# Top-16 selection for product keys: second removals and the 17th list value left out, threshold guarded

## The chip, the cores and the metric

One core of a Trainium2 chip runs the whole program in one launch. The metric is the device time in microseconds (us) from the start to the end of an execution; the time given is the median of several executions, and lower is better.

## What is computed

Eight sequences of 512 tokens with 128 channels pass through six layers. Two of them, peer_a and peer_b, are product-key expert layers, and the change lies in these alone:

```python
scores_a = jnp.einsum('bthd,hsd->bths', h, keys_a)
scores_b = jnp.einsum('bthd,hsd->bths', h, keys_b)
top_a_s, top_a_i = jax.lax.top_k(scores_a, K)
top_b_s, top_b_i = jax.lax.top_k(scores_b, K)
prod_s = top_a_s[..., :, None] + top_b_s[..., None, :]
...
top_scores, top_pos = jax.lax.top_k(prod_s_flat, K)
top_weights = jax.nn.softmax(top_scores, axis=-1)
weighted_v = jnp.einsum('bthk,bthkd->bthd', top_weights, sel_v)
```

There are 8 heads, 64 keys a side and K = 16. So for each token and head the sixteen largest of 64 x 64 pair sums get a softmax weight, and the expert rows of these pairs are averaged.

## The kernel before, in words

The kernel gathers nothing. For each token and head it finds a threshold that lies between the 16th and the 17th largest pair sum. Then it makes all 4096 pair sums less that threshold with TensorE, takes their exponential, sets what is below 1 to zero (the mask) and multiplies with the whole expert table.

**Mixing.** `peer_stage` (line 937) works on one sequence at a time in 128 slots. In a slot TensorE makes the sums of two heads for 128 pairs and 512 tokens into one of three bank pairs (`sums`, line 1330; it waits until the bank pair is free), ScalarE takes the exponential (line 1472), and one engine masks: VectorE (`D`, line 1228), GpSimd (`P`, a comparison at line 1306 and a product at line 1309) or ScalarE with TensorE (`A`, lines 1487 and 1348). The patterns `MASKERS`, `MASKERS_BUSY` and `MASKERS_LAST` say who masks which slot; the busy one (4 of 16 slots by GpSimd, 5 by `A`, 7 by VectorE) holds in slots 21 to 118. Six slots later TensorE mixes the masked weights with the table (`mix`, line 1353).

**Selection.** During these slots the next sequence's thresholds are found, in four tiles of 128 tokens, which start at slot 21 and every 24 slots after it (`find_tile`, line 1120; its step `at` is run behind the mask of slot 21 + 24 t + `at`). A tile has 16 lists of 64 scores (8 heads, 2 sides), eight at a time in one bank of PSUM, made by `key_scores` (line 1369) once the eight before are used. For each eight lists VectorE takes the 8 largest of each list (MAX8), removes them (line 1114, a value load and a replacement), takes the next 8 and removes these too; a reduction over what is left (line 1159) gives the 17th value. GpSimd then adds the candidate pairs (`candidates`, line 1279): those that can be among the best 17, 52 a head, in seven instructions. On these VectorE again takes 8, removes, takes 8, removes, and reduces for the 17th sum (lines 1165 to 1177). `find_offset` (line 1180) turns the 16th and 17th sums of all four tiles into the threshold, at slot 125; the masks of slots 126 and 127 stand behind it on VectorE.

**Order.** All five engines run their own instruction streams, in program order; semaphores join them. `chain.wait()` holds VectorE until its own earlier counted instructions are done. GpSimd takes a tile's candidates at slots 39 to 42 + 24 t, between its masks, and VectorE waits for them (`cand_ready`) at slot 46 + 24 t. `key_scores` waits for `scores_used`, which the last of the first eight removals signals.

**Sequences.** A stage runs one prologue (selection for sequence 0 alone, no mixing), seven sequences that mix one sequence and select for the next (the middle six in a loop), one that mixes alone with `MASKERS_LAST`, and a short end. So there are two prologues and fourteen sequences with both.

Of the kernel before, what the change touches and what calls it, by code (L numbers as in the profile page):

```python
# [22 lines left out]
P = 128  # L23
# [26 lines left out]
ROW_LEN = [RANKS // (i + 1) for i in range(RANKS)]  # L50
ROW_LENS = sorted(set(ROW_LEN), reverse=True)
CANDS = sum(ROW_LEN)
REACH = 80.0
STEEP = 2.0 ** 64
# [882 lines left out]
def peer_stage(nc, name, x_all, psum, w):  # L937
# [14 lines left out]
    with ExitStack() as ctx:  # L952
# [15 lines left out]
        top = sb("top", [P, LISTS, RANKS])  # L968
# [4 lines left out]
        limit = sb("limit", [P, TILES, PK_HEADS])  # L973
        offset_rest = sb("offset_rest", [P, TILES, PK_HEADS])
# [63 lines left out]
        BACK_BANK, SPLIT_BANK = 0, GROUPS  # L1038

# [43 lines left out]
        def sequence(seq, behind=True, main=True, ahead=True):  # L1083
# [17 lines left out]
            with nc.Block() as block:  # L1101

                @block.vector
                def _(dve):
# [15 lines left out]
                    def find_tile(t, at):  # L1120
# [10 lines left out]
                        def best_of(h, k):  # L1131
                            return best[:, t, h, 8 * k:8 * k + 8]

                        def cand_of(h):
                            return cand[:, h, :]

                        def cand_rest_of(h):
                            return cand_rest[:, h, :]


                        for half in range(2):
                            lists = range(half * HALF, (half + 1) * HALF)
                            if at == HALF_AT[half] + 1:
                                dve.wait_ge(scores_ready, 2 * t + half + 1)
                                if t >= 1 and half == 0:
                                    dve.wait_ge(cand_ready, t)
                                largest(lists, lambda n: top_of(n, 0), score)
                            if at == HALF_AT[half] + 3:
                                chain.wait()
                                without(lists, rest_of, lambda n: top_of(n, 0), score, scores_used)  # L1150
                            if at == HALF_AT[half] + 5:
                                dve.wait_ge(scores_used, 2 * t + half + 1)
                                largest(lists, lambda n: top_of(n, 1), rest_of)
                            if at == HALF_AT[half] + 7:
                                chain.wait()
                                without(lists, rest_of, lambda n: top_of(n, 1), rest_of)
                        if at == 17:
                            chain.wait()
                            nc.vector.tensor_reduce(top[:, :, TOPK], rest[:], AX_X,
                                                    ALU.max).then_inc(top_ready, 1)  # L1160

                        heads = range(PK_HEADS)
                        if at == 25:
                            dve.wait_ge(cand_ready, t + 1)
                            largest(heads, lambda h: best_of(h, 0), cand_of)
# [6 lines left out]
                        if at == 29:  # L1172
                            chain.wait()
                            without(heads, cand_rest_of, lambda h: best_of(h, 1), cand_rest_of)
                        if at == 31:
                            chain.wait()
                            chain.did(nc.vector.tensor_reduce(best[:, t, :, TOPK], cand_rest[:], AX_X,
                                                              ALU.max))

                    def find_offset():  # L1180
# [3 lines left out]
                                                          best[:, :, :, TOPK], ALU.add))  # L1184
                        chain.did(nc.vector.tensor_scalar(limit[:], best[:, :, :, 0], -1.0, REACH,
                                                          ALU.mult, ALU.add))
                        chain.wait()
                        chain.did(nc.vector.scalar_tensor_tensor(offset[:], offset[:], -0.5, limit[:],
# [89 lines left out]
                def _(pool):  # L1278
                    def candidates(t, nth):


                        if nth == 0:
                            pool.wait_ge(top_ready, t + 1)
# [578 lines left out]
```

## Time and profile before

| what | us |
|---|---|
| median of 3 runs | 5757.19 |
| lowest and highest run | 5750.82, 5760.58 |
| profiled execution, first to last instruction | 5753.4 |

The profiled execution is one execution of the same program; its span runs from its first to its last instruction, and what lies around the span is in the runs' times alone. In a busy table a row is one stretch of the span: its length, then the busy time of each engine with its number of instructions, then the granted clock of TensorE as a share of full speed. In a timeline a row is one or several merged instructions: start, duration, engine, line, operation, what it writes and reads, and in brackets the idle time of the engine before it with what ended it. The expert stages fill slices 12 to 24 and 29 to 40 of the 40 that the page shows.

### The profile page before, as it was taken

How to read it: one execution, taken by the hardware profiler on the slowest of the kernel's cores; microseconds unless marked ns; L12 is line 12 of the kernel's file. 1: busy time of each engine (PE TensorE's matmuls, PEld its weight loads, DVE VectorE, ACT ScalarE, POOL GpSimd, SP SyncE). 2: the span in 40 equal slices, each digit the busy share in tenths (PEclk: the TensorE clock that was granted, in tenths of full speed). 3: DMA queues.
4: the chain of work that ended last, by engine and by line, in shares of the span. 5: the costliest groups of instructions: out<-in, count | busy, mean ns of one | idle time of the engine just before them, and what ended most of it. 6: DMA issues, size and time to landing. Idle time of an engine off the chain costs nothing. (4 is left out here: it accounts for less than half of the span.)

```text
span 5753.4 us, 84145 instructions
## 1 busy us (share of the span) xinstructions
PE 4693.8 (82%) x25780; PEld 1883.9 (33%) x25780; DVE 4138.3 (72%) x15948; ACT 3865.4 (67%) x6453; POOL 2392.8 (42%) x1512
## 2 busy tenths in 40 slices
PE   0689999998866888888888978898578888888888
PEld 0455554554531222222222145455222222222221
DVE  7655555555667877778778866676677887787787
ACT  4226565655216888888888856666278888888887
POOL 5110000000114576558557522222155675586564
PEclk9989999999978999999999989999789999999999
DMA  2000000000000000000000000000000000000000
GB/s 58 0 0 1 1 1 1 1 1 1 0 0 1 1 1 1 1 1 1 1 1 1 1 1 2 2 1 1 1 1 1 1 1 1 1 1 1 1 1 15
DMA packets 19427, 16.27 MB, mean 3 GB/s; under 512 B 6592, under 2 KB 17280, under 8 KB 18944
## 3 DMA queue, kind: packets, MB, share of 16 engines
q1 hardware_dynamic: 9840, 7.15, 0.4%
q8 instruction: 236, 3.87, 0.3%
q10 hardware_dynamic: 9104, 3.22, 0.2%
q14 instruction: 247, 2.02, 0.1%
HBM read 8.28 MB, written 2.10 MB: 2 GB/s over the span
## 5 line engine op out<-in xcount | busy, mean ns | idle before, releaser
L1472 ACT ACTIVATE peer_a_weight<-psum 128x1024 f32<-128x1024 f32 x1024 | 993.4, 1032 | 175.3 <-PE psum L1341 169.8
L1472 ACT ACTIVATE peer_b_weight<-psum 128x1024 f32<-128x1024 f32 x1024 | 993.7, 1032 | 173.7 <-PE psum L1341 168.1
L1228 DVE SCALAR_TENSOR_TENSOR peer_a_weight<-psum,peer_a_weight 128x1024 f32<-128x1024 f32 x574 | 686.8, 1217 | 279.1 <-ACT peer_a_weight L1472 276.8
L1228 DVE SCALAR_TENSOR_TENSOR peer_b_weight<-psum,peer_b_weight 128x1024 f32<-128x1024 f32 x574 | 687.0, 1218 | 277.8 <-ACT peer_b_weight L1472 275.4
L1341 PE MATMUL psum<-peer_b_split_t,table 128*128 128x512 bf16 x2048 | 595.0, 392 | 151.3 <-DVE peer_b_weight L1228 97.5
L1341 PE MATMUL psum<-peer_a_split_t,table 128*128 128x512 bf16 x2048 | 593.1, 390 | 153.0 <-DVE peer_a_weight L1228 99.3
L1306 POOL TENSOR_SCALAR peer_a_mask<-peer_a_weight 128x1024 bf16<-128x1024 f32 x184 | 509.6, 2770 | 198.9 <-ACT peer_a_weight L1472 188.1
L1306 POOL TENSOR_SCALAR peer_b_mask<-peer_b_weight 128x1024 bf16<-128x1024 f32 x184 | 509.8, 2771 | 196.9 <-ACT peer_b_weight L1472 186.5
L1363 PE MATMUL psum<-peer_a_weight,w_expert 128*32 128x512 f32 x4096 | 550.3, 612 | 8.4 <-DVE peer_a_weight L1228 7.7
L1363 PE MATMUL psum<-peer_b_weight,w_expert 128*32 128x512 f32 x4096 | 548.8, 611 | 8.4 <-DVE peer_b_weight L1228 7.7
L678 DVE TENSOR_REDUCE att_neg_max<-psum 128x1 f32<-128x128 f32 (+3 forms) x512 | 250.6, 489 | 414.2 <-PE psum L819 413.2
L888 ACT ACTIVATE att_probs<-psum,att_neg_max 128x128 f32<-128x128 f32 (+3 forms) x512 | 271.6, 530 | 329.3 <-DVE att_neg_max L678 328.4
L888 ACT ACTIVATE lat_probs<-psum,lat_neg_max 128x128 f32<-128x128 f32 (+3 forms) x512 | 272.3, 532 | 256.4 <-DVE lat_neg_max L678 246.9
L730 POOL TENSOR_SCALAR lat_query_t<-lat_all_query_t,w_head_rows 128x512 f32<-128x512 f32 x128 | 206.4, 1613 | 506.4 <-PE psum L819 437.0
L1309 POOL TENSOR_TENSOR peer_a_weight<-peer_a_weight,peer_a_mask 128x1024 f32<-128x1024 f32 x184 | 393.3, 2137 | 15.4
L1309 POOL TENSOR_TENSOR peer_b_weight<-peer_b_weight,peer_b_mask 128x1024 f32<-128x1024 f32 x184 | 393.3, 2137 | 15.4
L817 PE MATMUL psum<-lat_key_t,lat_query_t 128*128 128x128 f32 (+3 forms) x1024 | 380.3, 455 | 22.6 <-POOL lat_query_t L730 17.9
L817 PE MATMUL psum<-att_xn_t,att_query_t 128*128 128x128 f32 (+3 forms) x1024 | 389.6, 463 | 6.5 <-ACT att_query_t L867 6.5
L1341 PEld LDWEIGHTS psum<-peer_b_split_t,table 128*128 128x128 bf16 x2048 | 155.0, 99 | 723.0 <-DVE peer_b_weight L1228 312.0
L1341 PEld LDWEIGHTS psum<-peer_a_split_t,table 128*128 128x128 bf16 x2048 | 154.5, 99 | 724.5 <-DVE peer_a_weight L1228 312.1
L678 DVE TENSOR_REDUCE lat_neg_max<-psum 128x1 f32<-128x128 f32 (+3 forms) x512 | 249.8, 488 | 193.9 <-PE psum L819 187.1
L141 POOL TENSOR_TENSOR att_rstd<-att_var_eps,minus_half 128x4 f32<-128x4 f32 x8 | 8.6, 1069 | 797.9 <-DVE att_var_eps L122 797.9
(376 smaller groups left out, 8867.8 us busy)
## 6 DMA issues: line engine op xcount, KB each, us to landing
out<-x_all SPq DMA_DIRECT2D x1, 2048.0 KB, 8.7
w_V<-in_V ACTq DMA_DIRECT2D x1, 512.0 KB, 10.2
w_att_Wv<-in_att_Wv ACTq DMA_DIRECT2D x1, 512.0 KB, 7.8
w_K<-in_K SPq DMA_DIRECT2D x1, 512.0 KB, 5.9
w_expert<-in_expert ACTq DMA_DIRECT2D x1, 512.0 KB, 7.9
w_att_Wo<-in_att_Wo SPq DMA_DIRECT2D x1, 512.0 KB, 8.4
wk_t<-in_att_Wk_t ACTq DMA_DIRECT2D x1, 512.0 KB, 9.5
w_keys_diag<-in_keys_diag SPq DMA_DIRECT2D x1, 512.0 KB, 10.2
```

The source lines that it names most:

```text
L141: nc.gpsimd.tensor_tensor(self.rstd[:], self.var_eps[:], self.half, ALU.pow).then_inc(self.rstd_ready, 1)
L678: nc.vector.reduce_max(neg_max[:, s % RING:s % RING + 1], banks[SCORES[s % DEPTH]][:, 0:width(s)], AX_X, negate=True).then_inc(max_ready, 1)
L730: nc.gpsimd.tensor_scalar(query_t[:, h % 2, :], all_query_t[:, lanes[h // HEADS], :], w["head_rows"][:, h % HEADS:h % HEADS + 1], None, AL ...
L817: nc.tensor.matmul(bank[:, 0:width(s)], query_t[:, h % 2, i * P:(i + 1) * P], key_t[:, lane, 0:width(s)], start=True, stop=False)
L888: nc.scalar.activation(probs[:, s % RING, 0:width(s)], banks[SCORES[s % DEPTH]][:, 0:width(s)], ACT.Exp, bias=neg_max[:, s % RING:s % RING ...
L1228: nc.vector.scalar_tensor_tensor(e, pair_banks(s), 0.0, e, ALU.is_ge, ALU.mult).then_inc(dve_weight, 1)
L1306: nc.gpsimd.tensor_scalar(mask[:], e, 1.0, None, ALU.is_ge).then_inc(pool_mask, 1)
L1309: nc.gpsimd.tensor_tensor(e, e, mask[:], ALU.mult).then_inc(pool_weight, 1)
L1341: last = nc.tensor.matmul(pair_banks(p)[:, k, :], w["table"][:, h + k, c, :], split_t[:, h + k, :], start=True, stop=True)
L1363: last = nc.tensor.matmul(banks[MIX_BANK][32 * k:32 * (k + 1), :], w["expert"][:, c, :], weight[:, p % RING, k % 2, :], start=(c == 0), st ...
L1472: nc.scalar.activation(weight[:, p % RING, :, :], pair_banks(p), ACT.Exp).then_inc(ready, 1)
```

## The change

Each list keeps 16 values. The second removals and both reductions for the 17th values are gone. A list's second maxima now signal GpSimd themselves, sixteen signals a tile. The candidate set is cut to 50 a head, of which the first is the largest of all; the maxima are taken over the other 49, so that two rounds give the 2nd to 17th sums, and the first is copied. The largest candidate that uses a 16th value of either side (the edge) is kept; where the 16th sum does not exceed it, the threshold is set just below the 16th sum instead of between the 16th and the 17th.

```diff
 RANKS = TOPK + 1
-ROW_LEN = [RANKS // (i + 1) for i in range(RANKS)]
+ROW_LEN = [min(RANKS // (i + 1), TOPK) for i in range(TOPK)]
...
+NEAR = 2.0 ** -18
+FAR = -1e30
...
-        top = sb("top", [P, LISTS, RANKS])
+        top = sb("top", [P, LISTS, TOPK])
...
+        LAST_B = TOPK - 1
+        LAST_A = sum(ROW_LEN) - 1
...
-                            return best[:, t, h, 8 * k:8 * k + 8]
+                            return best[:, t, h, 8 * k + 1:8 * k + 9]
...
-                            return cand[:, h, :]
+                            return cand[:, h, 1:]
...
-                            return cand_rest[:, h, :]
+                            return cand_rest[:, h, 1:]
...
                                 dve.wait_ge(scores_used, 2 * t + half + 1)
-                                largest(lists, lambda n: top_of(n, 1), rest_of)
-                            if at == HALF_AT[half] + 7:
-                                chain.wait()
-                                without(lists, rest_of, lambda n: top_of(n, 1), rest_of)
-                        if at == 17:
-                            chain.wait()
-                            nc.vector.tensor_reduce(top[:, :, TOPK], rest[:], AX_X,
-                                                    ALU.max).then_inc(top_ready, 1)
+                                for n in lists:
+                                    nc.vector.max(top_of(n, 1), rest_of(n)).then_inc(top_ready, 1)
...
                             dve.wait_ge(cand_ready, t + 1)
+                            chain.did(nc.vector.tensor_tensor(edge[:, t, :], cand[:, :, LAST_B],
+                                                              cand[:, :, LAST_A], ALU.max))
+                            chain.did(nc.vector.tensor_copy(best[:, t, :, 0], cand[:, :, 0]))
                             largest(heads, lambda h: best_of(h, 0), cand_of)
...
-                        if at == 29:
-                            chain.wait()
-                            without(heads, cand_rest_of, lambda h: best_of(h, 1), cand_rest_of)
-                        if at == 31:
-                            chain.wait()
-                            chain.did(nc.vector.tensor_reduce(best[:, t, :, TOPK], cand_rest[:], AX_X,
-                                                              ALU.max))
...
+                        chain.did(nc.vector.tensor_tensor(inside[:], edge[:], best[:, :, :, TOPK - 1],
+                                                          ALU.is_lt))
+                        chain.did(nc.vector.scalar_tensor_tensor(scale[:], best[:, :, :, TOPK - 1], -1.0,
+                                                                 best[:, :, :, 0], ALU.mult, ALU.max))
...
                         chain.wait()
-                        chain.did(nc.vector.scalar_tensor_tensor(offset[:], offset[:], -0.5, limit[:],
+                        chain.did(nc.vector.scalar_tensor_tensor(scale[:], scale[:], -NEAR,
+                                                                 best[:, :, :, TOPK - 1], ALU.mult,
+                                                                 ALU.add))
+                        chain.wait()
+                        chain.did(nc.vector.scalar_tensor_tensor(scale[:], inside[:], FAR, scale[:],
+                                                                 ALU.mult, ALU.add))
+                        chain.wait()
+                        chain.did(nc.vector.scalar_tensor_tensor(offset[:], offset[:], 0.5, scale[:],
+                                                                 ALU.mult, ALU.max))
+                        chain.wait()
+                        chain.did(nc.vector.scalar_tensor_tensor(offset[:], offset[:], -1.0, limit[:],
                                                                  ALU.mult, ALU.min))
...
-                            pool.wait_ge(top_ready, t + 1)
+                            pool.wait_ge(top_ready, LISTS * (t + 1))
```

## Rows read from the trace of the kernel before

**Rows 1.** The page, busy time of each engine over the span.
```profile
PE 4693.8 (82%) x25780; PEld 1883.9 (33%) x25780; DVE 4138.3 (72%) x15948; ACT 3865.4 (67%) x6453; POOL 2392.8 (42%) x1512
```

**Rows 2.** Busy tables: prologue, stretch, end, last sequence's stretch, sum over the fourteen stretches.
```profile
1666.80:1769.70 102.90, 27.36 (x71) 12.18 (x72) 76.36 (x608) 8.86 (x13) 10.75 (x31) 0.51 0.00 0
2190.40:2330.60 140.20, 122.03 (x666) 29.16 (x665) 115.17 (x581) 123.68 (x135) 121.83 (x77) 1.00 0.00 1
2330.60:2357.00 26.40, 17.20 (x130) 5.64 (x129) 18.22 (x72) 16.04 (x18) 4.68 (x2) 0.96 0.01 2
3180.50:3292.20 111.70, 102.61 (x589) 19.92 (x587) 99.75 (x87) 97.01 (x100) 61.31 (x26) 1.00 0.00 1
...
sum 1967.40, PE 1713.05 PEld 409.41 DVE 1612.59 ACT 1731.44 POOL 1705.23; mean PE 122.36 PEld 29.24 DVE 115.19 ACT 123.67 POOL 121.80
```

**Rows 3.** Waits in 2190.4 to 2330.6 us: who for whom, total, times, longest.
```profile
POOL peer_a_mask L1306 <- ACT peer_a_weight L1472: 13.9, 6, 6.9
...
PE psum L1341 <- DVE peer_a_weight L1228: 8.2, 9, 2.0
...
POOL peer_a_cand L1293 <- DVE peer_a_top L1159: 1.1, 2, 0.7
```

**Rows 4.** Timeline of one burst in that stretch.
```profile
2240.38 2.35 DVE L1228 SCALAR_TENSOR_TENSOR peer_a_weight<-psum,peer_a_weight 128x1024 f32<-128x1024 f32 x2
...
2241.66 1.04 PE L1341 MATMUL psum<-peer_a_split_t,table 128*128 128x512 bf16 x4 [1.06 <-DVE peer_a_weight L1228]
...
2243.41 2.77 POOL L1306 TENSOR_SCALAR peer_a_mask<-peer_a_weight 128x1024 bf16<-128x1024 f32 x1 [1.52 <-ACT peer_a_weight L1472]
```

**Rows 5.** Timeline of the first prologue, tile 0: removals and what follows them.
```profile
1686.24 0.09 DVE L1114 MATCH_VALUE_LOAD peer_a_rest<-peer_a_top,peer_a_rest 128x8 f32 x1
...
1687.81 1.14 DVE L1109 MAX8 peer_a_top<-psum 128x8 f32<-128x64 f32 x8
...
1691.85 0.09 DVE L1114 MATCH_VALUE_LOAD peer_a_rest<-peer_a_top,peer_a_rest 128x8 f32 x1
...
1694.84 1.87 POOL L1293 TENSOR_TENSOR peer_a_cand<-peer_a_top 128x136 f32<-128x136 f32 x7 [13.07 <-DVE peer_a_top L1159]
...
1702.92 0.09 DVE L1114 MATCH_VALUE_LOAD peer_a_cand_rest<-peer_a_best,peer_a_cand_rest 128x8 f32 x1
...
1704.39 1.10 DVE L1109 MAX8 peer_a_top<-peer_a_rest 128x8 f32<-128x64 f32 x8
```

**Rows 6.** Timeline of the end of a sequence: threshold, last masks, last mix.
```profile
2341.42 0.60 PE L1341 MATMUL psum<-peer_a_split_t,table 128*128 128x512 bf16 x2 [0.98 <-DVE peer_a_weight L1228]
...
2342.41 0.57 DVE L1177 TENSOR_REDUCE peer_a_best<-peer_a_cand_rest 128x8 f32<-128x416 f32 x1
...
2343.02 0.22 DVE L1183 TENSOR_TENSOR peer_a_offset<-peer_a_best 128x32 f32<-128x32 f32 x1
...
2343.15 0.18 DVE L1185 TENSOR_SCALAR peer_a_limit<-peer_a_best 128x32 f32<-128x32 f32 x1
2343.37 0.19 DVE L1188 SCALAR_TENSOR_TENSOR peer_a_offset<-peer_a_offset,peer_a_limit 128x32 f32<-128x32 f32 x1
...
2346.97 1.06 PE L1363 MATMUL psum<-peer_a_weight,w_expert 128*32 128x512 f32 x8 [1.10 <-DVE peer_a_weight L1228]
```

**Rows 7.** Timeline of TensorE in the first prologue: scores of the second eight lists.
```profile
1685.12 2.08 PE L1375 MATMUL psum<-w_keys_diag,peer_a_h_t 128*128 128x512 f32 x2 [2.96 <-DVE peer_a_rest L1114]
```

**Rows 8.** Groups of instructions: the second removals on the lists, busy us and mean ns.
```profile
L1114 DVE MATCH_REPLACE8 peer_a_rest<-peer_a_top,peer_a_rest 128x64 f32<-128x64 f32 x512 | 100.5, 209 | 0.0
...
L1114 DVE MATCH_VALUE_LOAD peer_a_rest<-peer_a_top,peer_a_rest 128x8 f32 x512 | 42.1, 82 | 1.0
```

**Rows 9.** Timeline of the stretch: candidates of tile 0, and a GpSimd mask's product.
```profile
2225.43 1.21 POOL L1293 TENSOR_TENSOR peer_a_cand<-peer_a_top 128x40 f32<-128x40 f32 x5
...
2227.43 1.00 DVE L1109 MAX8 peer_a_best<-peer_a_cand 128x8 f32<-128x52 f32 x8
...
2229.46 2.14 POOL L1309 TENSOR_TENSOR peer_a_weight<-peer_a_weight,peer_a_mask 128x1024 f32<-128x1024 f32 x1
```

More of the change, by code:

```diff
@@ L973, in peer_stage @@
         limit = sb("limit", [P, TILES, PK_HEADS])
+        edge = sb("edge", [P, TILES, PK_HEADS])
+        inside = sb("inside", [P, TILES, PK_HEADS])
+        scale = sb("scale", [P, TILES, PK_HEADS])
         offset_rest = sb("offset_rest", [P, TILES, PK_HEADS])
```

## The prediction, made before the change was run

> **What bounds the kernel now.** I read the page first. No engine carries the whole span: TensorE is busy 82% of it, VectorE 72%, ScalarE 67% [rows 1], so an answer must come from the stages that the change touches. These are the two expert stages, peer_a and peer_b, which run the same code. Each has a prologue that only prepares sequence 0, seven sequences that both mix and prepare the next one, and one that only mixes. So there are 2 prologues and 14 full sequences to price.
>
> The busy table [rows 2] shows three different places. In the **prologue** (102.9 us) VectorE works 76.4 us and every other engine little; there the selection is the path itself. In the **selection stretch** of a full sequence (slots 21 to 118) TensorE is busy 122.0 of 140.2 us, ScalarE 123.7, GpSimd 121.8 and VectorE 115.2: four engines near 85%, none full. The one shown stands for all: the fourteen together take 1967.4 us, 140.5 on average. In the **end of a sequence** (slots 119 to 127 and the turn, 26.4 us) nothing is full.
>
> The wait table of the stretch [rows 3] says who is late. TensorE's score-sum matmuls stand idle 8.2 us for VectorE's masks, in 9 pieces. GpSimd's masks wait 13.9 us for exponentials, of which 6.9 are the one wait ahead of its first mask, and its candidate sums 1.1 us for VectorE: 8.1 us in all. These are two ends of one chain, which the timeline shows link by link [rows 4]: VectorE is inside a run of list work and reaches two due masks only at 2240.38; TensorE gets its bank back and starts at 2241.66 after 1.06 us of idling, and GpSimd, which needs the exponential behind it, at 2243.41 after 1.52. That run consisted of second removals and a reduction, which the change takes out. So the reader should see bursts on VectorE that hold up a pipeline of three bank pairs, and a GpSimd that is idle little more than when they do.
>
> **Part 1, the prologue.** Here durations are taken from start to start. The second removals of the first eight lists take 1687.81 - 1686.24 = 1.57 us. Those of the other eight together with the reduction for the 17th value take 1694.84 - 1691.85 = 2.99 us, up to the start of GpSimd's candidate sums, which then start right behind the second maxima. The second removals on the candidates take 1704.39 - 1702.92 = 1.47 [rows 5], and their reduction 2343.02 - 2342.41 = 0.61 [rows 6]. That is 6.64 us a tile and 26.6 us for four tiles.
>
> Against that stand three costs. Two small instructions per tile, the edge maximum and the copy of the best sum, are not in the trace; the nearest rows are the threshold instructions, 0.13 us to the next one without a wait and 0.22 with one [rows 6]. They need no wait between them, so 0.26 a tile, 1.0 us; ends 0.5 (one of them in the shadow of its neighbour) and 1.8. The threshold gets five more instructions, two without and three with a wait of their own: 2 x 0.13 + 3 x 0.22 = 0.92 us (ends 0.65 and 1.1, all of them without or with a wait). Third, a new wait: the next eight lists' scores are only made once the first removals are done, and that matmul pair takes 1685.12 + 2.08 = 1687.20 [rows 7] at a granted clock of 0.51, the lower of the two levels, 1.2 GHz [rows 2]. Today the second removals cover it; without them VectorE is there at 1686.24, so 0.96 us stand open in tile 0. In the later tiles the candidate work of the tile before lies between and covers it; if it did not, 4 x 0.96 = 3.8. Net 26.6 - 1.0 - 0.9 - 1.0 = 23.7 us, for two stages **47 us** (ends 2 x (26.6 - 1.8 - 1.1 - 3.8) = 40 and 2 x (26.6 - 0.5 - 0.65 - 0.96) = 49). Shorter lists (49 against 52 elements) and 128 against 136 sums in GpSimd's first candidate row are left at nothing: a few nanoseconds each.
>
> A rule bears on this price. Instructions on VectorE start before their predecessor ends in these rows: a load of 82 ns and a replacement of 209 ns [rows 8] make a pair every 0.20 us (1.57 / 8). The Trainium skill (VectorE: DVE Perf Modes, section The DRAIN you can't avoid) says that the next operation does not start until the pipe is empty, and adds that one that nothing holds starts earlier. By the first half of that the sixteen removals of a tile would be worth 16 x (0.209 + 0.082) = 4.66 us where start to start gives 2 x 1.57 = 3.14, and the two prologues 12 us more, 5607 in all. The trace bears out the second half for these back-to-back pairs, so I use start to start.
>
> **Part 2, the stretch.** The VectorE work taken out is the same, 6.6 us a tile less 0.3, but it counts only as far as something waits for it. Two bounds come out alike [rows 2, 3]: TensorE without its waits for VectorE takes 140.2 - 8.2 = 132.0 us, GpSimd without its own 140.2 - 8.1 = 132.1. GpSimd's masks are not shortened, and nothing else feeds it. So the stretch gives between 0 and 8.1 us per sequence. That TensorE can run so dense is shown by the last sequence, which selects nothing: 102.6 of 111.7 us busy, 92% [rows 2]; 122.0 / 0.92 is 132.6. But there GpSimd is half idle; here both would be at 92%, and the first removals and both rounds of maxima stay and still come in bursts. I take **5.5 us**, two thirds of the bound, nearer to it because the waits shown hang on removed work. Fourteen times: 77 us (ends 0 and 113). GpSimd is late next.
>
> The queues: GpSimd's wait for the lists now counts sixteen signals instead of one, given three slots earlier; behind it in GpSimd's order stand the masks of the following slots, and none is moved. SyncE and the DMA queues get nothing. VectorE's wait for the candidates stays where it was, with its masks queued behind; today the candidates end at 2225.43 + 1.21 = 2226.64 and VectorE comes at 2227.43 [rows 9], 0.8 us to spare.
>
> **Part 3, the end of a sequence.** Two masks wait behind the last candidate work and the threshold [rows 6]. TensorE idles 0.98 us for a mask at 2341.42 and 1.10 us before the final mix at 2346.97. Removed: 1.47 + 0.61 = 2.08. Added: 0.92. VectorE reaches the last masks 1.16 us sooner; I take 1.0 for the sequence, so **14 us** for fourteen (ends -0.9 each, the added part alone, and +2.1).
>
> **Sum.** 47 + 77 + 14 = 138 us. The profiled execution spans 5753.4 us; the median of the runs is 5757.2, 3.8 above that span. So 5753.4 - 138 + 3.8 = **5619 us**.
>
> **The rivals.** *GpSimd takes the bound over at once*: the stretch gives 1 us and the tail 1, since GpSimd has only 8.1 us of idling in 140 and both it and TensorE would need over nine tenths. For it: four engines near 85% with nothing to buffer more than a few slots. Against: each large idle piece is tied to a removed burst. Time 5757 - 47 - 14 x 2 = 5682. *It gives more than the bound*: TensorE's other waits, on ScalarE's part of the masking, shrink as well and the tail gives its 2.1: 47 + 14 x (8.1 + 2.1) = 190, 5567. Against it: GpSimd's masks cannot go faster. *Slower*: VectorE is held at the candidates. With GpSimd full, its candidates for a tile come behind one more mask, 4.9 us (2.77 + 2.14) [rows 4, 9] later than now; VectorE, standing there with 0.8 us to spare, would hold its masks up to 4.1 us, four times a sequence. It decides from the point where the waits lengthen the stretch by over (47 + 14) / 14 = 4.4 us per sequence, 1.1 per tile; at 2 us per tile the time is 5757 - 61 + 112 = 5808. Against it: a mask held back holds TensorE back too, and then GpSimd catches up. *It does not do what it says*: the first MAX round behind a removal waits for something that the second removal hid, as the scores do in tile 0, everywhere; then the prologue shrinks to its low end and the stretch gives nothing, 5757 - 40 = 5717.
>
> **How the numbers follow.** Forecast 0.66; its own range 5578 (49 + 113 + 14 x 1.2 us) to 5689 (40 + 14 x 2 + 0). GpSimd at once 0.20, more than the bound 0.05, not what it says 0.04, all three faster; slower 0.03; nothing measurable 0.02, for the prologue would have to give nothing, against a path with VectorE alone on it. For 8 in 10 the range runs from 5574 to 5694, which takes in the forecast's own range and the rival at 5682. What a measurement can tell from no change is 0.2%, 11.5 us. Faster 0.95, same 0.02, slower 0.03.
>
> **What would show it.** The prologue from first norm to first sums should fall from 102.9 to about 79 us. The stretch should read 134 to 136 us, with TensorE's waits for masks under 3 us, GpSimd's waits behind its first mask under 3, and VectorE about 90 busy. GpSimd busy unchanged, its share of the stretch over 0.89. VectorE waiting for candidates inside the stretch, where none is listed now, would be the rival; a stretch still at 140 with VectorE idle would show that the bursts were not what held it. A prologue over 84 us would make part 1 wrong.

## The result and the profile after

The changed kernel takes 5610.09 us (median of 4 runs, 5608.91 to 5614.95) against 5756.58 for the kernel before in the same comparison; the ratio is 0.9751, with a 95% interval of 0.9737 to 0.9764. The forecast was 5619. The profiled execution spans 5608.2 us, 145.2 less than before. The page's busy times of the changed kernel, to be read against [rows 1]:

```profile
PE 4653.0 (83%) x25516; PEld 1878.7 (33%) x25780; DVE 3770.0 (67%) x12956; ACT 3864.3 (69%) x6453; POOL 2387.0 (43%) x1512
```

VectorE has lost 2992 instructions and 368 us. Less than half of that reached the end. The busy table of the changed kernel (first prologue, one stretch, one end, and the sum over the fourteen stretches) shows where, beside [rows 2]:

```profile
1667.60:1746.10 78.50, 27.18 (x70) 12.08 (x71) 51.21 (x421) 8.86 (x13) 10.50 (x31) 0.51 0.00 1
2153.20:2287.70 134.50, 120.40 (x653) 28.82 (x665) 93.38 (x404) 123.75 (x135) 120.96 (x74) 1.00 0.00 1
2287.70:2313.30 25.60, 17.14 (x128) 5.83 (x130) 17.30 (x62) 16.28 (x18) 5.49 (x5) 0.94 0.01 3
...
sum 1882.20, PE 1685.43 PEld 403.40 DVE 1307.04 ACT 1732.11 POOL 1693.03; mean PE 120.39 PEld 28.81 DVE 93.36 ACT 123.72 POOL 120.93
```

Prologues: 102.9 to 78.5, and 24.1 in peer_b, 48.5 us together. Stretches: 1967.4 - 1882.2 = 85.2 us, 6.1 each. Ends: the fourteen, taken from the start of the sums in slot 119 to the next sequence's first, lose 12.2 us in all. Together that is 145.9 us, for 145.2 less of span; slots 0 to 20 stayed within 1 us in all. TensorE's x653 against x666 before is a matter of missing records in the trace, so its busy time here reads some 2 us low.

The wait table of that stretch answers to [rows 3]:

```profile
POOL peer_a_mask L1317 <- ACT peer_a_weight L1483: 10.1, 7, 6.9
...
PE psum L1359 <- ACT peer_a_below L1498: 8.4, 15, 0.9
...
PE psum L1352 <- DVE peer_a_weight L1239: 3.1, 7, 0.8
```

In these tables TensorE's waits for VectorE's masks fell from 8.2 to 3.1 us and the longest from 2.0 to 0.8; GpSimd's behind its first mask from 7.0 to 3.2. Its wait for list maxima is gone. No row shows TensorE waiting for GpSimd. The middle row becomes important below: TensorE's own part of the masking, behind ScalarE, is as late as before.

About 1 us of the 3.1 is no waiting: where the first matmul of a pair is not recorded, its time counts as idle. In the first sequence other records are missing. Its stretch is as long, and its wait table (1773.8 to 1908.2 us) reads less:

```profile
1773.80:1908.20 134.40, 120.49 (x654) 28.82 (x665) 93.31 (x404) 123.72 (x135) 120.95 (x74) 1.00 0.00 1
```
```profile
PE psum L1352 <- DVE peer_a_weight L1239: 2.1, 5, 0.6
```

So the waits are about 2 us, 6 less than before, whose trace has all records. That is the whole 6.1 us that the stretch lost.

The timeline of the changed kernel in the first prologue (answers to [rows 5, 7]) and at the end of the sequence ([rows 6]):

```profile
1685.82 1.11 DVE L1161 MAX8 peer_a_top<-peer_a_rest 128x8 f32<-128x64 f32 x8
1685.84 2.08 PE L1386 MATMUL psum<-w_keys_diag,peer_a_h_t 128*128 128x512 f32 x2 [2.96 <-DVE peer_a_rest L1121]
1687.95 1.15 DVE L1116 MAX8 peer_a_top<-psum 128x8 f32<-128x64 f32 x8 [1.02 <-PE psum L1386]
...
1693.89 0.17 DVE L1166 TENSOR_TENSOR peer_a_edge<-peer_a_cand 128x8 f32<-128x8 f32 x1 [1.92 <-POOL peer_a_cand L1304]
1693.98 0.17 DVE L1168 COPY peer_a_best<-peer_a_cand 128x8 f32<-128x8 f32 x1
1694.05 0.98 DVE L1116 MAX8 peer_a_best<-peer_a_cand 128x8 f32<-128x49 f32 x8
...
2298.62 0.20 DVE L1180 TENSOR_TENSOR peer_a_offset<-peer_a_best 128x32 f32<-128x32 f32 x1
...
2299.90 0.19 DVE L1199 SCALAR_TENSOR_TENSOR peer_a_offset<-peer_a_offset,peer_a_limit 128x32 f32<-128x32 f32 x1
...
2301.09 2.35 DVE L1239 SCALAR_TENSOR_TENSOR peer_a_weight<-psum,peer_a_weight 128x1024 f32<-128x1024 f32 x2
...
2303.49 1.07 PE L1374 MATMUL psum<-peer_a_weight,w_expert 128*32 128x512 f32 x8 [1.33 <-DVE peer_a_weight L1239]
```

The new wait for scores is the 1.02 us at 1687.95. Edge and copy take 1694.05 - 1693.89 = 0.16 us. The threshold from its first instruction to the last offset takes 1.28 us, where it took 0.35, and the last mix still waits for the masks behind it.

### The profile page after: what moved, and what is told of

The parts are those of the page before. It is cut to its first block and busy times, and to the rows that moved or that the text cites. A ratio compares the mean times of both kernels' runs of the same rounds, so it can differ in the third digit from the quotient of the medians.

```text
span 5608.2 us, 80889 instructions
## 1 busy us (share of the span) xinstructions
PE 4653.0 (83%) x25516; PEld 1878.7 (33%) x25780; DVE 3770.0 (67%) x12956; ACT 3864.3 (69%) x6453; POOL 2387.0 (43%) x1512
## 5 line engine op out<-in xcount | busy, mean ns | idle before, releaser
L1352 PE MATMUL psum<-peer_b_split_t,table 128*128 128x512 bf16 x1923 | 566.1, 390 | 123.0 <-DVE peer_b_weight L1239 58.3
L1352 PE MATMUL psum<-peer_a_split_t,table 128*128 128x512 bf16 x1923 | 567.9, 391 | 119.1 <-DVE peer_a_weight L1239 56.1
L1320 POOL TENSOR_TENSOR peer_b_weight<-peer_b_weight,peer_b_mask 128x1024 f32<-128x1024 f32 x184 | 393.2, 2137 | 15.3
L1320 POOL TENSOR_TENSOR peer_a_weight<-peer_a_weight,peer_a_mask 128x1024 f32<-128x1024 f32 x184 | 393.2, 2137 | 15.3
## 6 DMA issues: line engine op xcount, KB each, us to landing
w_V<-in_V ACTq DMA_DIRECT2D x1, 512.0 KB, 10.5
```

Source lines behind the costliest of these rows:

```text
L1320: nc.gpsimd.tensor_tensor(e, e, mask[:], ALU.mult).then_inc(pool_weight, 1)
L1352: last = nc.tensor.matmul(pair_banks(p)[:, k, :], w["table"][:, h + k, c, :], split_t[:, h + k, :], start=True, stop=True)
```

## The experiments

All stand on the changed kernel but for one, which says so. One table holds what is read of each; the text behind it then goes by what was asked. The columns are the time (median, or the single run of e1, e2, e4, e5, e8, e12 and e13), the first prologue, one full stretch of peer_a, in it the time TensorE waited for VectorE's masks, the stretch less these waits, and VectorE's and GpSimd's busy time. The traces of the changed kernel, e1, e2, e3 and e4 lack about thirteen matmul records a stretch, so their waits read about 1 us too long and their rest as much too short; the other traces lack none. For a comparison with those, e5's row stands best for the changed kernel: its stretch differs by 0.2 us.

| kernel | time | prologue | stretch | waits | rest | VectorE | GpSimd |
|---|---|---|---|---|---|---|---|
| before | 5756.6 | 102.9 | 140.2 | 8.2 | 132.0 | 115.2 | 121.8 |
| changed | 5610.1 | 78.5 | 134.5 | 3.1 | 131.4 | 93.4 | 121.0 |
| e1 lists again | 5667.2 | 86.6 | 137.1 | 5.6 | 131.5 | 109.7 | 121.8 |
| e2 lists, other steps | 5663.2 | 88.0 | 136.4 | 4.8 | 131.6 | 109.6 | 120.8 |
| e4 candidates again | 5690.6 | 86.2 | 135.9 | 4.6 | 131.3 | 98.9 | 121.0 |
| e5 no guard | 5596.3 | 77.4 | 134.3 | 2.0 | 132.3 | 93.2 | 121.0 |
| e3 GpSimd less | 5631.6 | 78.7 | 135.8 | 4.5 | 131.3 | 99.2 | 92.2 |
| e8 TensorE more | 5710.0 | 86.6 | 139.6 | 1.6 | 138.0 | 93.6 | 121.0 |
| e9 fewer `A` | 5657.1 | 78.7 | 136.6 | 9.8 | 126.8 | 100.5 | 120.1 |
| e10 lag two | 6038.3 | 78.5 | 161.6 | 0.6 | 161.0 | 93.0 | 122.7 |
| e6 24-slot pattern | 5580.1 | 78.6 | 133.2 | 3.7 | 129.5 | 105.1 | 106.8 |
| e12 before, 24-slot | 5731.5 | 102.7 | 139.4 | 8.8 | 130.6 | 127.8 | 107.1 |
| e13 turned by 12 | 5756.1 | 78.7 | 143.8 | 12.1 | 131.7 | 105.0 | 104.4 |
| e14 one more `P` | 5901.1 | 78.6 | 150.0 | 12.6 | 137.4 | 103.2 | 121.0 |

### What each removed part was worth

**e1** puts the second removals on the lists and the reduction back, into the steps where they stood; nothing reads what they leave (added work only).

```diff
+                        for half, again in ((0, 7), (1, 16)):
+                            if at == again:
+                                dve.wait_ge(top_ready, LISTS * t + HALF * (half + 1))
+                                without(range(half * HALF, (half + 1) * HALF), rest_of,
+                                        lambda n: top_of(n, 1), rest_of)
+                        if at == 17:
+                            chain.wait()
+                            chain.did(nc.vector.tensor_reduce(unused[:], rest[:], AX_X, ALU.max))
```

> The changed kernel with the second removals on the lists and the reduction over what is left put back at their old steps (7, 16 and 17 of a tile); nothing reads what they make, and GpSimd no longer waits for them. Theory (bursts in front of due masks): the selection stretch, 134.45 us on average after the change and 140.5 before, goes back up by more than half of the 6.1, to 138 or more, with TensorE's waits for masks up from 3.1 to over 6 us. The prologue, 78.5 us, rises by 8 to 12 (in part under the wait for scores and under GpSimd's candidates). Total about 5610 + 20 + 14 x 4 = 5686. Rival (the candidates' second removals held the pipeline, not the lists'): the stretch stays within 1 us of 134.4, total about 5630.

**e2** adds the same, but in steps in which VectorE has little other selection work: 19 and 21 for the halves, 23 for the reduction.

```diff
+                        for half, again in ((0, 19), (1, 21)):
...
+                        if at == 23:
```

> The same work put back as in e1_lists_again, with the same instructions on VectorE, but at steps 19, 21 and 23 of a tile, where no other selection step of VectorE falls. Theory (it is where the work stands in front of masks, not VectorE's sum): the stretch stays under 136 us and TensorE's waits for masks under 4.5. Rival (VectorE's busy sum sets the pace): the stretch as in e1_lists_again, 138 or more. Prologue up by up to 4.4 us a tile less GpSimd's 1.9, so 10 to 18 us in 78.5. Total by the theory about 5610 + 2 x 14 + 14 x 1 = 5652.

**e4** puts back the second removals on the candidates and their reduction, unread too.

```diff
+                        if at == 29:
+                            chain.wait()
+                            without(heads, cand_rest_of, lambda h: best_of(h, 1), cand_rest_of)
+                        if at == 31:
+                            chain.wait()
+                            chain.did(nc.vector.tensor_reduce(unused[:, 0:PK_HEADS], cand_rest[:, :, 1:],
+                                                              AX_X, ALU.max))
```

> The changed kernel with the second removals on the candidates and the reduction of what is left put back at their old steps (29 and 31 of a tile); nothing reads what they make. Theory: the stretch rises by what e1_lists_again does not bring, 2 to 4 us, to 136.5 to 138.5, as steps 29 and 31 stand in the same slots as the next tile's 5 and 7; the end of a sequence rises from 25.5 by 1 to 2 us, since the same two masks stand behind it; the prologue by 4 x 2.1 = 8.3 us. Total about 5610 + 17 + 14 x (3 + 1.5) = 5690. Rival (only the lists' removals held the pipeline): stretch within 1 us of 134.4, total about 5645.

The wait tables of the stretch, e1, e2 and e4 in turn:

```profile
PE psum L1361 <- DVE peer_a_weight L1248: 5.6, 9, 0.8
...
PE psum L1361 <- DVE peer_a_weight L1248: 4.8, 9, 0.9
...
PE psum L1360 <- DVE peer_a_weight L1247: 4.6, 7, 2.2
```

Against the changed kernel, e1 costs 8.1 us in the prologue and 2.6 in the stretch, and nothing at the end. e2 costs 9.5 and 1.9. e4 costs 7.7 in the prologue, 1.4 in this stretch (in six of the fourteen 2.9, where it reads 137.3 to 137.5; 2.1 on average) and about 2 us in each end. In all three the rest column stays at 131.3 to 131.6 while the waits column moves, so what the removals cost in the stretch is TensorE's wait for masks behind them. It is less than expected: e1 stayed under its 138, and e4's average at the lower end of its range. The two parts together, 4.7 us, do not make up the 6.1 that the change gave; both put back at once was not tried. The same work in quiet steps (e2) cost 0.7 us less per stretch than in its old place (e1). At 136.4 us and 4.8 of waits e2 met neither its theory (under 136 and 4.5) nor its rival (138): for this work, position mattered little. VectorE's 16 us more per stretch become 1.9 to 2.6 us on the path.

**e5** leaves out the guard: the edge, and the threshold's instructions that use it. It computes the threshold without the case that the guard is for, so it gives the guard's price and is no kernel to use.

```diff
-                            chain.did(nc.vector.tensor_tensor(edge[:, t, :], cand[:, :, LAST_B],
-                                                              cand[:, :, LAST_A], ALU.max))
...
-                        chain.did(nc.vector.scalar_tensor_tensor(offset[:], offset[:], -1.0, limit[:],
+                        chain.did(nc.vector.scalar_tensor_tensor(offset[:], offset[:], -0.5, limit[:],
```

> The changed kernel without the added guard: no edge maximum, and the threshold from four instructions fewer waits as before (half of the 16th and 17th sums, clipped by the limit); the case that the guard is for is left out. It prices the added part. Theory: per prologue 0.1 us for each of four tiles (edge) and 1.0 for the threshold, so the prologue falls from 78.5 to about 77.2; the end of a sequence falls by 1.0 in fourteen sequences; the stretch by 0.1 or nothing. Total about 5610 - 3 - 14 = 5593. Rival (the threshold stands in the shadow of TensorE's last mixes): prologue as said, end unchanged, total 5607.

The wait table of its stretch, from a trace with all records (x666):

```profile
PE psum L1336 <- DVE peer_a_weight L1223: 2.0, 5, 0.6
```

It saves 13.8 us: about 1 us a prologue and 0.85 us an end (mean of fourteen), so the threshold's 0.93 us stand on the path almost whole there. The stretch gains only 0.2.

### Who is late next: GpSimd or TensorE

**e3** moves one mask of 16 from GpSimd to VectorE (`P` to `D`).

```diff
-MASKERS_BUSY = "PADAPDADPADDPDAD"
+MASKERS_BUSY = "PADAPDADDADDPDAD"
```

> The changed kernel with one of GpSimd's four masks in 16 slots given to VectorE in the selection stretch (3 GpSimd, 5 ScalarE, 8 VectorE); all results as before. Theory (after the change GpSimd is what is late next, 120.9 of 134.4 us busy): the stretch falls below 131, towards TensorE's 120.4 plus its 8.4 for ScalarE's masking, so 129 to 131, total 5610 - 14 x 4.5 = 5547. Rival (TensorE with ScalarE's masking sets the pace already, or VectorE's bursts still do): the stretch stays at 134 or rises, total 5605 to 5640.

The same stretch of e3, in the busy table and in the wait table:

```profile
2157.20:2293.00 135.80, 121.18 (x652) 28.20 (x664) 99.16 (x410) 124.04 (x135) 92.21 (x64) 1.00 0.00 1
```
```profile
POOL peer_a_mask L1317 <- ACT peer_a_weight L1483: 35.3, 10, 5.8
...
PE psum L1352 <- DVE peer_a_weight L1239: 4.5, 7, 1.5
```

GpSimd has 28.8 us less to do and now idles 35.3 us for exponentials. The stretch became 1.3 us longer, by TensorE's 1.4 us more of waiting for VectorE; the time is 0.9778 of before (0.9762 to 0.9794), not the changed kernel's 0.9751. The theory failed and the rival held: GpSimd did not hold the changed kernel's stretch. VectorE's extra mask alone could hide a gain, but then the rest column would have fallen, and it stayed.

**e8** loads TensorE instead: each score matmul is issued twice, eight more per stretch.

```diff
+                        nc.tensor.matmul(banks[SIDE_BANK], h_t[:, t * P:(t + 1) * P],
+                                         w["keys_diag"][:, half * BANK:(half + 1) * BANK], start=True,
+                                         stop=True)
```

> The changed kernel with each matmul pair of key scores made twice into the same bank; nothing else changes. In the stretch that is eight more of about 1.0 us on TensorE alone. New theory (TensorE sets the pace of the stretch): it rises by 6 to 8.5 us, to 140.5 to 143. Rivals (GpSimd, or VectorE's bursts, set it, and TensorE, 120.4 of 134.4 busy, has 14 us free): it rises by under 3. The prologue rises by 8 to 11 us, as there the scores are waited for at the lower clock. Total by the theory 5610 + 20 + 14 x 7.5 = 5735.

The busy table of e8, and two rows of its timeline, an added pair and what follows it:

```profile
2176.10:2315.70 139.60, 128.86 (x681) 32.17 (x680) 93.64 (x404) 123.61 (x135) 120.97 (x74) 1.00 0.00 1
```
```profile
2178.80 1.02 PE L1389 MATMUL psum<-w_keys_diag,peer_a_h_t 128*128 128x512 f32 x2
2179.65 1.03 PE L1352 MATMUL psum<-peer_a_split_t,table 128*128 128x512 bf16 x4
```

The stretch went up by 5.1 us though VectorE and GpSimd do what they did; against e5 it is 5.3. TensorE is busy 6.6 us longer than in e5 (128.9 against 122.3), so an added pair takes 0.82 us, not the 1.0 of the expectation; from start to start these rows show 0.85. TensorE's waits for VectorE are 0.4 us shorter than e5's (1.6 against 2.0) and those for ScalarE's part 0.9 (7.3 against 8.2). So 6.6 us were added, these waits took up 1.3, and four fifths reached the time. The theory had 6 to 8.5 us for its dearer pairs; it is nearer than the rival (under 3). Of GpSimd's 28.8 us nothing reached the time.

**e9** takes work from TensorE: one `A` mask of 16, in the pattern's second slot, goes to VectorE.

```diff
-MASKERS_BUSY = "PADAPDADPADDPDAD"
+MASKERS_BUSY = "PDDAPDADPADDPDAD"
```

> The changed kernel with one of ScalarE's five masks in 16 slots given to VectorE in the selection stretch (4 GpSimd, 4 ScalarE, 8 VectorE); results as before. New theory (TensorE sets the pace): 6 fewer lowerings take 6 x 0.88 = 5.3 us off TensorE, 7 us more work on VectorE brings 1 to 3 us of waits, as in e3_pool_three: the stretch reads 130 to 132.5 and the total 5550 to 5580. Rival (VectorE's masks set the pace, as e3_pool_three showed them to cost 1.4 us): the stretch rises to 135.5 or more, total over 5620.

```profile
PE psum L1352 <- DVE peer_a_weight L1239: 9.8, 9, 1.5
```

The rest column fell by 5.5 us against e5's, as it should with fewer `A` (5.3 expected). But the waits for VectorE's masks, in the wait table of its stretch, rose from about 2 us to 9.8, and the total is 47 us above the changed kernel: the rival's outcome. The stretch shown ran at a granted clock of 1.00; eight of the fourteen ran at 0.99 and took 138.0 us. What TensorE saves, VectorE takes back as lateness when the masks stand badly.

**e10** asks whether TensorE's other wait, 8.4 us for ScalarE's part of the `A` masks, can be taken off by issuing that pass a slot later.

```diff
-        LOWER_LAG = 1
+        LOWER_LAG = 2
```

> In the changed kernel TensorE's extra score pass for a mask made by ScalarE is issued two slots behind instead of one, so that it need not wait 8.4 us per stretch for ScalarE's intermediate result. Theory (TensorE's issue sets the pace of the stretch, every wait of it adds): that wait falls below 3 us, the stretch to 129 to 131 us, the total to 5540 to 5565. Rival (the three bank pairs bind: the wait is only renamed): TensorE waits as long or longer for the exponential that now comes a slot later, the stretch is 134 us or more and the total 5605 or above.

The wait table of e10's stretch, and two rows of its timeline:

```profile
PE psum L1352 <- ACT peer_a_weight L1483: 38.7, 30, 2.0
...
PE psum L1352 <- DVE peer_a_weight L1239: 0.6, 1, 0.6
```
```profile
2294.27 0.59 PE L1359 MATMUL psum<-peer_a_below,w_minus_ident_bf 128*128 128x512 bf16 x2
2296.46 0.61 PE L1352 MATMUL psum<-peer_a_split_t,table 128*128 128x512 bf16 x2 [1.60 <-ACT peer_a_weight L1483]
```

The old wait is gone from the table, and a worse one stands there. With three bank pairs the sums of slot s need the pair of slot s - 3. The pass for that slot now ends just ahead of them (2294.27), its exponential only then, and TensorE idles 1.60 us. Thirty such waits make 38.7 us; the rest of 161.0 less these is 122.3, near e5's 132.3 less its 8.2 for ScalarE's part, 124.1. The theory was wrong about the gain and the rival right in kind, though at 27 us a stretch instead of about none.

### Where the masks stand

**e6** uses a pattern of 24 slots, which is a tile's period, so that each tile meets the same masks at the same steps: 5 `P`, 6 `A` and 13 `D`, against 6, 7.5 and 10.5 of 24. The expectation counts 5 `A` and 14 `D`, which is not what the pattern holds.

```diff
-MASKERS_BUSY = "PADAPDADPADDPDAD"
+MASKERS_BUSY = "DPADAPDADDPDADPDDADPDDDA"
...
-                return pattern[p % len(pattern)]
+                return pattern[(p - FIRST_TILE if busy else p) % len(pattern)]
```

> The changed kernel with a pattern of 24 slots, one tile long and fixed to the tile's steps, in the selection stretch: 5 masks by GpSimd, 5 by ScalarE with TensorE, 14 by VectorE, with VectorE's masks kept out of the slots with much list work; results as before. New theory (TensorE sets the pace; each mask by ScalarE costs it 0.6 us of lowering and some 0.28 us of waiting, each of its waits for VectorE comes on top): 20 instead of 30 such masks in the stretch take 8.8 us off TensorE's 131.4 and its waits for VectorE stay between 2 and 6, so the stretch reads 125 to 129 and the total 5480 to 5535. Rival (VectorE's bursts set it): 15 more masks on VectorE are 18 us more work there, 111 in all, and the stretch stays over 133, total over 5590.

The busy table of its stretch:

```profile
2152.30:2285.50 133.20, 120.67 (x655) 27.53 (x653) 105.06 (x415) 119.53 (x129) 106.81 (x70) 1.00 0.00 1
```

It is faster than both kernels: 5580.06 us, ratio to before 0.9691 (0.9675 to 0.9708). The stretch reached 133.2, short of what was expected, and the total stayed between theory and rival. Part of the shortfall is the miscount: ScalarE's instructions (x129 against x135) show six fewer `A` masks, not ten, which at the expectation's 0.88 us are worth 5.3, not 8.8. VectorE does 11.7 us more in this stretch than in the changed kernel, and TensorE waits for it 3.7 us, against about 2.

**e12** is the kernel *before* with this pattern and nothing else.

> The kernel before, with the 24-slot pattern of masks that made the changed kernel faster by 30 us. Theory (the pattern spends VectorE time that the change freed, and VectorE's lateness is what TensorE waits for): VectorE goes from 115 to about 127 us busy per stretch, TensorE's waits for its masks from 8 to 11 to 15 us, the stretch to 142 to 147 us, the total to 5780 to 5850. Rival (the pattern is simply better placed, independent of the removals): the stretch falls by 1 us as it did in the changed kernel, total 5725 to 5745.

The busy table of its stretch:

```profile
2190.00:2329.40 139.40, 121.42 (x654) 27.53 (x652) 127.81 (x592) 119.61 (x129) 107.14 (x70) 1.00 0.00 1
```

Here the theory failed and the rival held. VectorE is the busiest of all engines, 127.8 of 139.4 us, and yet the time fell to 5731.5. The pattern gives about 1 us a stretch with the change and without it, and the change gives about 6 with either pattern. The two add; the pattern does not spend what the change freed.

**e13** turns the same 24 slots by half a period.

```diff
-MASKERS_BUSY = "DPADAPDADDPDADPDDADPDDDA"
+MASKERS_BUSY = "ADPDDADPDDDADPADAPDADDPD"
```

> The changed kernel with the same 24-slot pattern turned by 12 slots: the same number of masks on each engine (to within one or two at the edges), but the run of masks away from VectorE now lies where VectorE has little selection work. Theory (VectorE's masks inside its selection runs are what TensorE waits for, so position decides): waits for VectorE 5 to 9 us against 3.7, stretch 135 to 139 us, total 5605 to 5660. Rival (only the mix of engines counts): stretch 133 to 134 us, total 5575 to 5592.

```profile
POOL peer_a_mask L1317 <- ACT peer_a_weight L1483: 37.2, 12, 5.5
...
PE psum L1352 <- DVE peer_a_weight L1239: 12.1, 14, 2.6
```

The wait table of e13: the same mix of engines, 12.1 us of waits for VectorE instead of 3.7, and a stretch 10.6 us longer (the expectation had been 2 to 6). This stretch ran at a granted clock of 0.98; the eight at 1.00 are as long, and there the waits read 15.3. Where the masks stand thus undoes the whole change: 5756.1 against 5752.9 for before in the same comparison.

**e14** gives GpSimd one mask more of 24, in step 21, so that it is as busy as in the changed kernel.

```diff
-MASKERS_BUSY = "DPADAPDADDPDADPDDADPDDDA"
+MASKERS_BUSY = "DPADAPDADDPDADPDDADPDPDA"
```

> The changed kernel with the 24-slot pattern and one more mask of each 24 moved from VectorE to GpSimd: GpSimd about as busy as in the changed kernel (121 us per stretch), VectorE about 95, ScalarE's masks as in the 24-slot pattern. Theory (TensorE's issue sets the pace, waits on VectorE add to it): waits for VectorE 2 to 3 us, stretch 131.5 to 132.7 us, total 5555 to 5575. Rival (GpSimd at nine tenths holds the stretch): stretch 133.5 us or more and total above 5583, with TensorE waiting for GpSimd.

It is slower than the kernel before, ratio 1.0254 (1.0237 to 1.0271), far beyond the theory. The rival's bounds hold (133.5 us or more, over 5583), but not its mechanism: TensorE's waits are for VectorE, and VectorE's for GpSimd. (VectorE reads 103.2 us busy, not 95: one mask of 24 is four a stretch at some 1.2 us, which leaves about 100, and the edge instruction takes 0.99 us in each of its three tiles, where e6 shows 0.17.) The wait table of its stretch, then its timeline around one tile's candidates:

```profile
DVE peer_a_edge L1166 <- POOL peer_a_cand L1304: 15.2, 3, 5.1
PE psum L1352 <- DVE peer_a_weight L1239: 12.6, 7, 3.9
```
```profile
2269.92 2.76 POOL L1317 TENSOR_SCALAR peer_a_mask<-peer_a_weight 128x1024 bf16<-128x1024 f32 x1
2272.76 2.13 POOL L1320 TENSOR_TENSOR peer_a_weight<-peer_a_weight,peer_a_mask 128x1024 f32<-128x1024 f32 x1
2274.85 0.31 POOL L1304 TENSOR_TENSOR peer_a_cand<-peer_a_top 128x64 f32<-128x64 f32 x1
2275.19 0.99 DVE L1166 TENSOR_TENSOR peer_a_edge<-peer_a_cand 128x8 f32<-128x8 f32 x1 [5.07 <-POOL peer_a_cand L1304]
...
2280.96 1.03 PE L1352 MATMUL psum<-peer_a_split_t,table 128*128 128x512 bf16 x2 [3.02 <-DVE peer_a_weight L1239]
2281.92 1.94 PE L1374 MATMUL psum<-peer_a_weight,w_expert 128*32 128x512 f32 x8
```

The new mask, 2269.92 to 2274.85, stands in GpSimd's order ahead of the tile's last candidate sum. VectorE stands 5.07 us at the edge, its masks come late, and TensorE idles 3.02. This happens four times a sequence (15.2 us in the stretch, the fourth in the end), and costs 16.4 us a stretch and 6.6 an end against e6 (means of fourteen): 14 x 23.0 = 322, which is all of the 321 us between the two. GpSimd is busy 121.0 of 150.0 us here: it was not full, it was in the wrong order.

## Why the prediction was right, and where it was not

**The bound and the mechanism held.** TensorE idle behind masks that stand behind removals was the reading; the waits fell by about as much as the stretch, and came back in part in e1, e2 and e4, the rest of the stretch unchanged. One reading was too wide: the run ahead of 2240.38 also holds a round of maxima, 1.1 of its 4.8 us (from 2235.61), which stays.

**Part 1 held, two of its small terms were off.** 23.7 us a prologue were forecast, 24.3 came (mean of the two). The score wait was 1.02 for 0.96 in tile 0, but the later tiles were not covered in full: all waits for scores in the prologue went from 1.6 to 3.4 us, so this term was 1.8, not 1.0. Edge and copy cost 0.16 a tile, not 0.26, which gives 0.4 back. The threshold grew by 0.93, as the sum had it (0.92). So corrected the sum gives 23.3; of the 1.0 us left over, VectorE's shorter waits for candidates (7.9 to 7.6) show 0.3, and the remainder is open. The price of a removal pair by its starts was right: by durations the prologue would have lost 29.7 us. The Trainium skill (VectorE: DVE Perf Modes, section The DRAIN you can't avoid) lets an instruction that nothing holds start early, and this half of its rule is what the pairs show. That 5607, the total by the other half, lies near the measured time is chance: the missing us came from the stretch.

**Part 2 came out right in size, but its second limit did not bind.** 5.5 us a stretch were taken from a bound of 8.1, and 6.1 came. The two thirds of the bound were a choice, and that they came so near is in part luck. The step that failed is "GpSimd is late next", with GpSimd's 132.1 us as a second limit: with 28.8 us less on GpSimd (e3) nothing was gained, with TensorE's work up (e8) the stretch followed. Whether the stretch could fall below 132.1 with GpSimd's work as it is was not tested. TensorE is late next, and it is held by about 2 us for VectorE and 8.2 for ScalarE on top of its work. Of the signs named, TensorE's waits are under 3 once the missing records are allowed for, and GpSimd's missed by a little, with 3.2. VectorE was 93.4 busy for "about 90", since the fourth tile's candidate removals (steps 29 and 31 fall on slots 122 and 124) lie in the end of the sequence, and e1's list work keeps VectorE busy 4.1 us a tile (16.3 / 4), not the 4.56 of part 1, which held a hand-over to GpSimd.

**Part 3 held in sum.** 14 us were forecast for the ends, 12.2 came. e4 and e5 show its two terms there: the candidates' removed work is worth about 2 us an end, and the guard takes about 0.85 of it back. Both had been forecast on VectorE (2.08 and 0.92).

**The rivals.** GpSimd at once (5682) fell: its stretch gives 1 us where 6.1 came, and e3 shows why. More than the bound (5567) did not come: ScalarE's part of the masking stayed at 8.2 to 8.4 us. The slower one was a real mechanism, priced at up to 4.1 us of waiting per tile; e14 shows it at 5.1. But the change does not set it off, since none of its GpSimd masks falls on step 21, right ahead of a tile's last candidate sum: its stretch has no wait of VectorE for candidates. The estimate that a held-back mask lets GpSimd catch up was too kind: in e14 the waiting of a sequence (about 20 us) reached the time in full and a little more.

**Open.** Why e6's stretch stops at 133.2, beyond the miscount, was not tried further. The 24-slot pattern was compared at two phases alone. What the two removed parts cost together, beyond their 4.7 us one by one, was not measured.

## What to carry to other kernels

Where several engines are busy near 85%, take the one that feeds the pipeline and split its stretch into work and waits by releaser: here the rest stood at 131.3 to 131.6 us through five kernels, and only the waits moved. Compare the instruction counts first: thirteen missing matmul records made 2 us of waiting read as 3. Busy shares did not tell who was late: VectorE at 127.8 of 139.4 us was harmless in one order, GpSimd at 121 of 150 ruinous in another. Before moving work between engines, look at what the moved piece stands in front of in its new queue, and choose a pattern whose period is that of the work it has to avoid.

## What had not been expected of the hardware

TensorE's granted clock fell where it had idled. The busy table of e14 around the wait above, two windows:

```profile
2240.00:2275.00 35.00, 28.64 (x148) 6.65 (x148) 22.85 (x92) 25.51 (x28) 27.87 (x18) 0.95 0.00 1
2275.00:2290.00 15.00, 11.23 (x48) 2.34 (x50) 11.86 (x70) 9.23 (x11) 9.90 (x5) 0.77 0.00 1
```

Behind the 3.02 us of idling the clock reads 0.77 on average, a mix of the two levels (2.4 and 1.2 GHz): a pair of sums takes 1.03 us, where it takes 0.60 at full clock, and eight mix matmuls 1.94 instead of 1.06. In e14's stretch this shows as 125.7 us of TensorE busy against 120.7 in e6 for the same work, about 5 of the 16.4 us. In the changed kernel, whose longest wait for a mask is at most 0.8 us, the stretch runs at 1.00 throughout.

What a lower clock costs depends on what TensorE would otherwise wait for. In e14 three stretches at 0.97 take 148.2 to 148.3 us, the others at 0.95 149.4 to 150.4. In e13 two stretches of the busy table, at 1.00 and 0.98, and the wait table of the first, to be read with the 12.1 us of the second:

```profile
1773.30:1917.10 143.80, 119.85 (x656) 28.59 (x655) 104.82 (x414) 119.86 (x130) 104.38 (x69) 1.00 0.00 1
2173.20:2317.00 143.80, 122.84 (x656) 28.94 (x655) 105.00 (x414) 119.88 (x130) 104.38 (x69) 0.98 0.00 1
```
```profile
PE psum L1352 <- DVE peer_a_weight L1239: 15.3, 17, 2.6
```

TensorE is busy 3 us longer in the second and waits 3.2 us less for masks, and the stretch is as long: here the lower clock cost nothing.
